# Expert products of layer 1, merged: two experts' key and value, or four experts' query, in one 512-column matmul and one PSUM bank

## The chip, the cores and the metric

The kernel runs on the 8 cores of one Trainium2 chip (two dies of four cores). Each core is given one of two batch elements and computes the output rows of two of its eight row tiles of 128; the cores don't talk to each other. The time of a run is the device time of the slowest core, in microseconds (us). One execution was also profiled, on the slowest of its cores.

## The reference

Two layers, each with a cross-attention block and a feed-forward block, on x of shape (2, 1024, 256). What the change touches is in the last block of layer 1: self-attention whose key, query and value projections are a mixture of 8 experts.

```python
n1 = _layernorm(x, ln1_w, ln1_b)
rw = _gating(n1.reshape(b * t, c), smha_sim, smha_gates, MIN_ATT).reshape(b, t, -1)   # 8 gate weights per row
q = jnp.einsum('btc,ech,bte->bth', n1, q_proj, rw)      # c = 256, h = 128, e = 8
k = jnp.einsum('btc,ech,bte->bth', n1, k_proj, rw)
v = jnp.einsum('btc,ech,bte->bth', n1, v_proj, rw)
# then causal attention over one head of 128, an output projection of 8 experts,
# and a mixture of 8 experts of feed-forward (gelu), with the same gating
```

The gating normalizes the rows, multiplies by a matrix of 8 columns, subtracts a sigmoid, ranks the eight logits and takes a softmax over the chosen ones.

## The kernel before

**Tiles.** A core holds all 1024 rows of its batch element as 8 tiles of 128 rows (`TILES`), in two halves of four (`CHUNKS`, the argument `c` of the stage functions), and two further tiles, numbers 8 and 9, with the rows that the core owns (`OWN`). Keys and values are computed for tiles 0 to 7 (256 columns: 128 of key, 128 of value), queries for tiles 8 and 9 alone (128 columns).

**A product** is the projection of one tile by one expert. On TensorE it is `mm3`: each operand is split in an upper and a lower float32r part, and for each of two halves of the contraction three matmuls are added up in one PSUM bank (upper by upper, upper by lower, lower by upper): six matmuls. The stationary operand is the turned, normalized tile (TRR its upper part, TRL or TRLO its lower), the moving one the weights of that expert (WQKVP, laid out per row as half, expert, columns of query, key, value). VectorE then multiplies the bank by the expert's gate weight per row and adds it to the tile's row of KV or QOWN: `tensor_scalar` for expert 0 (L2356), `scalar_tensor_tensor` for the others (L2359), each of which waits for the one before it.

**Banks and waits.** `late_bank` takes banks 4 to 7 in turn for the products; `wide` takes banks 0 to 3 for transposes, logits and the like. `claim` makes TensorE wait until the last reader of the bank is done, `filled` and `arrived` tell the reader that the last matmul is done, `released` and `drained` the other way round. So four products can be queued ahead of VectorE.

**Order.** All five engines walk the same list, `attention_plan()`, whose last part is `late_plan()`: each stage function yields operations with due times, `MOVES`, `SHIFTS` and `SPREADS` move them by hand-set amounts (`SPREADS` by an amount for each further operation of that name), and `timetable` sorts them. Every engine executes its share in that order and waits in place. The stages that matter here, for half 0 and then half 1:

- `gating`: layer norm statistics (`stat_x`, `lean`, `stat`, `center`, `scale`, on VectorE), transposes of the normalized tiles (`turn_n1`), the lower parts on VectorE (`lower`), selection of the own rows by matmuls (`take_rows`, `take_turned`), `logits`, the ranking (`gate`, L2031 on) and the softmax that gives the gate weights (`softmax`, up to L2077).
- `products`: for the four tiles of the half and then its own tile, eight products each, and `turn_qk`, a transpose of the finished key or query (L909), which waits for the last product of its tile.

The products of half 0 are due while the layer norm and gating of half 1 run; those of half 1 follow its softmax. After them come scores, softmax, values, output projection and the second mixture of experts, none of which can start before the last query is done. GpSimd splits the weights of that second mixture: W1 beside the gate of half 1, W2 only once the last product has been read off (it waits for `("qkv", TILES + OWN - 1, EXPERTS - 1)`); SyncE waits for the same to load WO.

Of the kernel before, what the change touches and what calls it, by code (L numbers as in the profile page):

```python
# [21 lines left out]
ALU = mybir.AluOpType  # L22
# [13 lines left out]
TILES = N // P  # L36
# [8 lines left out]
EXPERTS = 8  # L45
# [201 lines left out]
def timetable(stages):  # L247
# [5 lines left out]

WEIGHT_ORDER = range(EXPERTS)

CHAIN = {1: [("stat_x", 0)], 2: [("stat_x", 1)], 4: [("lean",)], 5: [("plain", 0)], 6: [("plain", 1)], 7: [("stat", 0)], 8: [("stat", 1)],
         9: [("center", 0)], 10: [("center", 1)], 12: [("scale", 0)], 13: [("scale", 1)], 14: [("turn_n1", 0), ("square", 0)],
         15: [("turn_n1", 1), ("square", 1)], 16: [("take_rows",)], 17: [("lower", 0)], 18: [("lower", 1)], 19: [("logits",), ("take_turned",)],
# [113 lines left out]
def products(c, t):  # L372


    tiles = (*range(4 * c, 4 * c + 4), TILES + c)
    for n, i in enumerate(tiles):
        for e in range(EXPERTS):
            yield t + 0.6 * (EXPERTS * n + e), ("product", i, e)
        yield t + 0.6 * (EXPERTS * n + EXPERTS + 2), ("turn_qk", i)


# [27 lines left out]
SPREADS = {("evac2", 0): 0.2, ("evac2", 1): 0.2, ("f1", 0): 0.3, ("f1", 1): 0.2, ("f2", 0): -2.0, ("f2", 1): -0.4,  # L409
         ("ffn_in", 0): 0.1, ("ffn_in", 1): -0.2, ("g2", 0): -0.5, ("g3", 1): -0.2, ("lin", 0): -0.2, ("lin", 1): -0.6,  # L410
         ("max2", 0): -0.3, ("max2", 1): 0.1, ("norm", 0): -1.1, ("norm", 1): 0.4, ("out2", 0): 0.1, ("out2", 1): -0.2,
         ("product", 1): 0.7, ("pv2", 0): 0.3, ("pv2", 1): -0.6, ("score2", 0): 0.2, ("t_lin", 0): -0.2, ("t_lin", 1): -0.4,
         ("t_xat", 0): 0.5, ("t_xat", 1): 1.7, ("turn_qk", 0): 1.5, ("turn_qk", 1): -1.8, ("w1", 0): -0.4,
         ("weights", 0): 0.9, ("wf1", 0): 0.9, ("wf2", 0): 0.5, ("xevac", 0): 0.7, ("xevac", 1): 0.1, ("xmax", 0): -0.6,
         ("xmax", 1): -0.5, ("xout", 0): 0.4, ("xout", 1): -0.1, ("xpv", 0): -0.2, ("xpv", 1): -0.2, ("xscore", 0): 0.1}
# [45 lines left out]
def build(nc, a, out):  # L461

    ctx = ExitStack()
    with ctx:
# [358 lines left out]
        def filled(ins, key):  # L823
            ins.then_inc(bank_full[uses[key][0]], 1)
# [8 lines left out]
        def drained(eng, key):  # L833

            eng.wait_ge(bank_free[uses[key][0]], uses[key][2])
# [33 lines left out]
        def _(pe):  # L869
# [34 lines left out]
            def qk_transposes(i, bank):  # L904

                claim(("qk1", i), [bank])
                drained(pe, ("qkv", i, EXPERTS - 1))
# [153 lines left out]
            for op, n, *at in attention_plan():  # L1061
# [232 lines left out]
                elif op == "out2":  # L1294
                    drained(pe, ("yv", n))
                    first = wide(1)
                    claim(("yo", n), [first])
                    for i in range(4):
                        ins = nc.tensor.transpose(PS[:, first, P * i:P * i + P], YOUT[n % 2][:, P * i:P * i + P], ident[:, :])  # L1299
                    filled(ins, ("yo", n))  # L1300
                elif op == "turn_n1":
                    for i in (4 * n + 2 * at[0], 4 * n + 2 * at[0] + 1):
                        gate_turn(0, i, wide(1))
                elif op == "logits":
                    gate_logits(0, n, wide(1))
                elif op == "turn_qk":
                    qk_transposes(n, wide(1))
                elif op == "product":
                    e = at[0]
                    key = ("qkv", n, e)  # L1310
                    if n == 0:
                        pe.wait_ge(wqkv_split, 1 + WEIGHT_ORDER.index(e))
                    if n >= TILES and e == 0:
                        pe.wait_ge(own_lower, n - TILES + 1)
                    bank = late_bank()
                    claim(key, [bank])
                    cols = slice(HA, 3 * HA) if n < TILES else slice(0, HA)
                    filled(mm3(PS[:, bank, 0:cols.stop - cols.start], lambda w, k: gate_part(0, w, n)[:, k],
                               lambda w, k: WQKVP[w][:, k, e, cols]), key)

# [72 lines left out]
        def _(sp):  # L1393
# [155 lines left out]
            arrived(sp, ("qkv", TILES + OWN - 1, EXPERTS - 1))  # L1549
            wload("wo", WO, "wo", "e p f -> p e f")  # L1550

            od = out.rearrange("(i p) d -> p i d", p=P)
# [291 lines left out]
        def _(dve):  # L1844
# [280 lines left out]
            for op, n, *at in attention_plan():  # L2125
# [219 lines left out]
                elif op == "gate":  # L2345
                    gate(0, n)
                elif op == "softmax":
                    gate_softmax(0, n)
                elif op == "product":
                    e = at[0]  # L2350
                    key = ("qkv", n, e)
                    arrived(dve, key)
                    dst = KV[:, n, :] if n < TILES else QOWN[:, n - TILES, :]
                    src, w = PS[:, uses[key][0], 0:(2 * HA if n < TILES else HA)], rw[:, 0, n, e:e + 1]
# [49 lines left out]
        def _(pool):  # L2404
# [144 lines left out]
                split(W2[:, e], W2P[0][:, e], W2P[1][:, e], w2_split)  # L2549

            loaded(pool, "w2")
            arrived(pool, ("qkv", TILES + OWN - 1, EXPERTS - 1))
            for e in range(EXPERTS - 1):
                split_w2(e)
            power("n2", CHUNKS)
# [71 lines left out]
```

## Time and profile before

| | us |
|---|---|
| time, median of 3 runs (lowest to highest) | 620.73 (618.47 to 622.38) |
| span of the profiled execution, slowest core (core 1) | 615.5 |
| spans of the eight cores | 604.8 to 615.5 |
| TensorE matmuls busy in that span | 492.8 (80%) |
| TensorE weight loads | 309.7 (50%) |
| VectorE | 349.9 (57%) |
| ScalarE | 233.6 (38%) |
| GpSimd | 180.0 (29%) |

The profiled execution has a span, from its first to its last instruction, and no device time of its own; the device time of a run holds the span and what lies around it. Busy shares are averages over the whole program. PE is TensorE's matmuls, PEld its weight loads, DVE VectorE, ACT ScalarE, POOL GpSimd. Matmuls overlap in their pipeline, so the duration of one is longer than the distance to the next; the spacing of starts tells what a matmul costs in a row of them.

### The profile page before, as it was taken

How to read it: one execution, taken by the hardware profiler on the slowest of the kernel's cores; microseconds unless marked ns; L12 is line 12 of the kernel's file. 1: busy time of each engine (PE TensorE's matmuls, PEld its weight loads, DVE VectorE, ACT ScalarE, POOL GpSimd, SP SyncE). 2: the span in 40 equal slices, each digit the busy share in tenths (PEclk: the TensorE clock that was granted, in tenths of full speed). 3: DMA queues.
4: the chain of work that ended last, by engine and by line, in shares of the span. 5: the costliest groups of instructions: out<-in, count | busy, mean ns of one | idle time of the engine just before them, and what ended most of it. 6: DMA issues, size and time to landing. Idle time of an engine off the chain costs nothing.

```text
span 615.5 us, 8571 instructions; the slowest of 8 cores (604.8 to 615.5 us)
## 1 busy us (share of the span) xinstructions
PE 492.8 (80%) x2988; PEld 309.7 (50%) x2988; DVE 349.9 (57%) x782; ACT 233.6 (38%) x518; POOL 180.0 (29%) x269
## 2 busy tenths in 40 slices
PE   5818889999998937789797874369798699798798
PEld 2304544344432314234585663234335699796688
DVE  2407957877771575256639475253642786863455
ACT  3502006667677721617616242044354013002172
POOL 2920113132323332402725312640220007206210
PEclk9757959999999985658989797596756899798989
DMA  8892910090200070910000007717006100002000
GB/s 232 200 186 74 208 29 2 2 180 2 41 2 3 1 143 19 212 21 18 0 1 2 1 0 244 115 65 94 4 1 224 49 2 1 1 2 68 1 0 19
DMA packets 30217, 37.96 MB, mean 62 GB/s; under 512 B 10314, under 2 KB 24544, under 8 KB 29536
## 3 DMA queue, kind: packets, MB, share of 16 engines
q1 hardware_dynamic: 29888, 34.28, 24.9%
q0 software_dynamic: 288, 3.15, 1.7%
q8 instruction: 24, 0.39, 0.3%
q14 instruction: 17, 0.14, 0.1%
HBM read 30.33 MB, written 6.79 MB: 60 GB/s over the span
## 4 chain that ended last, share of the span: by engine, by line
PE 59%; DVE 20%; DMA 7%; issue 6%; ACT 5%; SPq 2%; POOL 1%; DVEq 0%; ACTq 0%
PE PS L871 54%; DVE ARENA L2133 3%; DMA ARENA<-xq_parts 2%; ACT ARENA L1659 2%; DVE stats L1880 2%; DMA X<-in_x 2%; DVE H L1890 1%; DMA ARENA<-qk_parts 1%; DVE H L1898 1%; DVE H L1907 1%; PE PS L1056 1%; SPq L855 1%; DVE ARENA L2196 1%; PE PS L1299 1%; PE PS L1186 1%
## 5 line engine op out<-in xcount | busy, mean ns | idle before, releaser
L871 PE MATMUL PS<-ARENA 128*17 128x512 f32 (+12 forms) x840 | 143.7, 449 | 25.8 <-DMA ARENA<-qk_parts 14.4
L2133 DVE TENSOR_REDUCE ARENA<-PS 128x1 f32<-128x128 f32 (+7 forms) x128 | 90.2, 750 | 35.1 <-PE PS L871 34.3
L1659 ACT ACTIVATE ARENA<-PS 128x512 f32<-128x512 f32 (+3 forms) x192 | 82.1, 497 | 69.8 <-PE PS L871 69.1
L871 PEld LDWEIGHTS PS<-ARENA 128*17 128x17 f32 (+4 forms) x840 | 41.2, 99 | 97.9 <-issue 38.8
L2444 POOL TENSOR_TENSOR rstd<-var,halves 128x4 f32<-128x4 f32 (+1 forms) x17 | 18.2, 1070 | 175.5 <-DVE var L1885 96.1
L871 PE MATMUL PS<-WQKVP,TRR 128*128 128x256 f32 (+1 forms) x320 | 61.8, 296 | 7.0 <-DVE ARENA L2356 6.9
L2471 POOL TENSOR_SCALAR_AFFINE_SELECT ARENA<-ARENA 128x128 f32<-128x128 f32 x128 | 36.5, 296 | 94.1 <-ACT ARENA L1659 91.9
L871 PEld LDWEIGHTS PS<-WQKVP,TRR 128*128 128x128 f32 x320 | 53.2, 205 | 7.7 <-issue 4.8
L871 PE MATMUL PS<-ARENA,W 77*17 77x512 f32 (+2 forms) x152 | 47.7, 647 | 9.4 <-DMA ARENA<-W 6.7
L1570 ACT ACTIVATE H<-X,lean,rstd 128x256 f32<-128x256 f32 x32 | 16.7, 590 | 61.2 <-DVE lean L1875 61.2
L871 PE MATMUL PS<-WQKVP,TRL 128*128 128x256 f32 x128 | 38.0, 297 | 0.0
L871 PE MATMUL PS<-W,ARENA 96*128 96x77 bf16 x256 | 22.1, 242 | 15.1 <-DMA ARENA<-xq_parts 10.4
L2359 DVE SCALAR_TENSOR_TENSOR ARENA<-PS,rw,ARENA 128x256 f32<-128x256 f32 x56 | 27.1, 484 | 9.4 <-PE PS L871 6.8
L871 PEld LDWEIGHTS PS<-ARENA,W 77*17 77x17 f32 (+2 forms) x152 | 14.3, 146 | 32.9 <-issue 26.6
L871 PE MATMUL PS<-TR,W 128*128 128x512 f32 x48 | 28.7, 746 | 1.6 <-ACT TR L1666 0.9
L871 PEld LDWEIGHTS PS<-W,ARENA 96*128 96x128 bf16 x256 | 18.4, 126 | 22.5 <-issue 14.9
L871 PE MATMUL PS<-maskq,identb 128*128 128x128 bf16 x128 | 29.1, 233 | 0.0
L871 PEld LDWEIGHTS PS<-WQKVP,TRL 128*128 128x128 f32 x128 | 26.5, 207 | 0.0
L1056 PE MATMUL PS<-ident,H 128*128 128x128 f32 x48 | 10.9, 358 | 18.8 <-ACT H L1570 13.6
L871 PE MATMUL PS<-WF2P,HT 128*128 128x256 f32 x192 | 25.2, 294 | 0.0
L1734 ACT ACTIVATE ARENA<-PS 77x512 f32<-77x512 f32 x32 | 18.5, 592 | 17.2 <-PE PS L871 17.2
L871 PEld LDWEIGHTS PS<-WF2P,HT 128*128 128x128 f32 x192 | 24.7, 202 | 0.1
(275 smaller groups left out, 903.9 us busy)
## 6 DMA issues: line engine op xcount, KB each, us to landing
ARENA<-qk_parts SPq DMA_DIRECT2D x36, 128.0 KB, 7.5
ARENA<-in_w SPq DMA_DIRECT2D x2, 2048.0 KB, 10.6
ARENA<-in_wqkv POOLq DMA_DIRECT2D x2, 1536.0 KB, 13.6
ARENA<-in_wf SPq DMA_DIRECT2D x2, 1024.0 KB, 7.6
BC<-in_bcast SPq DMA_DIRECT2D x1, 1920.0 KB, 15.2
qk_parts<-ARENA SPq DMA_DIRECT2D x4, 384.0 KB, 5.7
ARENA<-qk_parts SPq DMA_DIRECT2D x4, 384.0 KB, 6.3
qk_parts<-ARENA SPq DMA_DIRECT2D x2, 768.0 KB, 5.4
```

The source lines that it names most:

```text
L855: eng.dma_start(YPACK[c][g][ROWS + r:ROWS + r + 1, :, :].rearrange("o h (t s) -> o (h t) s", s=P), ymparts[32 * g:32 * g + 32, c % 2, r, : ...
L871: return nc.tensor.matmul(o, lhsT, rhs, start=start, stop=stop, **kw)
L1056: ins = nc.tensor.transpose(PS[:, bank, P * k:P * k + P], H[:, i, P * k:P * k + P], ident[:, :])
L1186: ins = nc.tensor.transpose(PS[:, first, P * i:P * i + P], XOUT[n % 2][:, P * i:P * i + P], ident[:, :])
L1570: nc.scalar.activation(H[:, i, :], X[:, i, :], ACT.Identity, scale=rstd[:, i:i + 1], bias=lean[:, i:i + 1]).then_inc(plain_ready, 1)
L1659: ins = nc.scalar.activation(PROB[GRP * (step % 2) + j][:, 0:w], PS[:, uses[key][0], 0:w], ACT.Exp, scale=HD ** -0.5)
L1734: released(nc.scalar.activation(YPROB[GRP * (n % 2) + j], PS[0:T, uses[key][0], :], ACT.Exp, scale=HD ** -0.5), key)
L1880: ins = v.bn_stats(stats[:, i, :], src[:, i, :])
L2133: ins = v.tensor_reduce(negm[:, n % 2, TPB * j + st:TPB * j + st + 1], PS[:, bank:bank + 2, :].rearrange("p b s -> p (b s)")[:, 0:P * (st ...
L2359: ins = v.scalar_tensor_tensor(out=dst, in0=src, scalar=w, in1=dst, op0=ALU.mult, op1=ALU.add)
L2444: g.tensor_tensor(rstd[:, 4 * k:4 * k + w], var[:, 4 * k:4 * k + w], halves[:, 0:w], ALU.pow).then_inc(rstd_ready, 1)
L2471: g.affine_select(out=prob, in_=prob, compare_op=ALU.is_ge, fill=0.0, base=0, pattern=[[1, P]], channel_multiplier=-1).then_inc(cleared, 1)
```

## The change

A product becomes one of two experts for tiles 0 to 7 (2 x 256 columns) and of four experts for tiles 8 and 9 (4 x 128 columns), still in one bank and six matmuls. VectorE does the same operation per expert, each on its part of the bank; the bank is released after the last of them. Within a bank `link` orders the operations (a count that the instruction raises and VectorE waits for), across banks `drained`, as before. The due time of a merged product is that of its last expert, and the spacing added to the products of half 1 goes from 0.7 to 1.5 per product. Waits for the last product name the last part.

```diff
+def experts_of(i, part):
+    width = 2 if i < TILES else 4
+    return range(width * part, width * part + width)
+
+def parts_of(i):
+    return EXPERTS // len(experts_of(i, 0))
...
-        for e in range(EXPERTS):
-            yield t + 0.6 * (EXPERTS * n + e), ("product", i, e)
+        for part in range(parts_of(i)):
+            yield t + 0.6 * (EXPERTS * n + experts_of(i, part)[-1]), ("product", i, part)
...
-         ("product", 1): 0.7,
+         ("product", 1): 1.5,
...
                 elif op == "product":                                   # TensorE
-                    e = at[0]
-                    key = ("qkv", n, e)
+                    experts = experts_of(n, at[0])
+                    first, count = experts[0], len(experts)
+                    key = ("qkv", n, at[0])
                     if n == 0:
-                        pe.wait_ge(wqkv_split, 1 + WEIGHT_ORDER.index(e))
+                        pe.wait_ge(wqkv_split, 1 + max(WEIGHT_ORDER.index(e) for e in experts))
...
-                    filled(mm3(PS[:, bank, 0:cols.stop - cols.start], lambda w, k: gate_part(0, w, n)[:, k],
-                               lambda w, k: WQKVP[w][:, k, e, cols]), key)
+                    filled(mm3(PS[:, bank, :].rearrange("p (e f) -> p e f", e=count), lambda w, k: gate_part(0, w, n)[:, k],
+                               lambda w, k: WQKVP[w][:, k, first:first + count, cols]), key)
...
                 elif op == "product":                                   # VectorE
-                    if e == 0:
-                        ins = v.tensor_scalar(dst, src, w, None, ALU.mult)
-                    else:
-                        drained(dve, ("qkv", n, e - 1))
-                        ins = v.scalar_tensor_tensor(out=dst, in0=src, scalar=w, in1=dst, op0=ALU.mult, op1=ALU.add)
-                    released(ins, key)
+                    width = 2 * HA if n < TILES else HA
+                    if at[0] > 0:
+                        drained(dve, ("qkv", n, at[0] - 1))
+                    for e in experts:
+                        lo = width * (e - experts[0])
+                        src, w = PS[:, uses[key][0], lo:lo + width], rw[:, 0, n, e:e + 1]
+                        if e == 0:
+                            ins = v.tensor_scalar(dst, src, w, None, ALU.mult)
+                        else:
+                            ins = v.scalar_tensor_tensor(out=dst, in0=src, scalar=w, in1=dst, op0=ALU.mult, op1=ALU.add)
+                        if e == experts[-1]:
+                            released(ins, key)
+                        else:
+                            link(ins)
```

What the list's order becomes where it matters: in half 0, `turn_n1` of the second pair of tiles and `take_rows` of half 1 come before the first query part, and only that part stands between them and `logits`; the second query part follows `take_turned` and precedes `gate`. (Before, one query product stood between the two `turn_n1`, six followed `take_rows`, and one followed `take_turned`.) In half 1 all four `turn_qk` of tiles 4 to 7 follow the last query part; before, that of tile 4 came ahead of the last two query products.

## Rows read from the trace of the kernel before

**Rows 1.** The page: the chain that ended last, by engine and by line.

```profile
PE 59%; DVE 20%; DMA 7%; issue 6%; ACT 5%; SPq 2%; POOL 1%; DVEq 0%; ACTq 0%
...
PE PS L871 54%; DVE ARENA L2133 3%; DMA ARENA<-xq_parts 2%; ACT ARENA L1659 2%; DVE stats L1880 2%; DMA X<-in_x 2%; DVE H L1890 1%; DMA ARENA<-qk_parts 1%; DVE H L1898 1%; DVE H L1907 1%; PE PS L1056 1%; SPq L855 1%; DVE ARENA L2196 1%; PE PS L1299 1%; PE PS L1186 1%
```

**Rows 2.** That chain in order of time, 440 to 615: start, us, what, instructions.

```profile
486.93 8.92 PE PS L871 x60
...
499.41 0.40 DVE ARENA L2356
...
506.00 2.42 PE PS L871 x18
...
510.65 11.15 PE PS L871 x84
...
531.74 0.49 DVE ARENA L2356
532.28 25.72 PE PS L871 x204
...
559.46 0.36 DVE QOWN L2359
```

**Rows 3.** Timeline of TensorE, three stretches: start, us, engine, line, operation.

```profile
298.62 0.62 PE L871 MATMUL PS<-TRR,WF1P 128*128 128x512 f32 x2
...
299.30 0.62 PE L871 MATMUL PS<-TRR,WF1P 128*128 128x512 f32 x2
...
538.38 0.40 PE L871 MATMUL PS<-WQKVP,TRR 128*128 128x256 f32 x2
...
538.74 0.40 PE L871 MATMUL PS<-WQKVP,TRR 128*128 128x256 f32 x2
...
557.15 0.39 PE L871 MATMUL PS<-WQKVP,TRR 128*128 128x128 f32 x2
...
557.49 0.39 PE L871 MATMUL PS<-WQKVP,TRR 128*128 128x128 f32 x2
...
559.14 0.28 PE L871 MATMUL PS<-WQKVP,TRLO 128*128 128x128 f32 x1
```

**Rows 4.** Timeline of VectorE, 486 to 532.

```profile
499.90 3.43 DVE L2359 SCALAR_TENSOR_TENSOR ARENA<-PS,rw,ARENA 128x256 f32<-128x256 f32 x6
...
517.82 1.70 DVE L2359 SCALAR_TENSOR_TENSOR QOWN<-PS,rw,QOWN 128x128 f32<-128x128 f32 x4
...
523.72 0.34 DVE L2359 SCALAR_TENSOR_TENSOR QOWN<-PS,rw,QOWN 128x128 f32<-128x128 f32 x1
523.98 0.31 DVE L2031 TENSOR_SCALAR ssr<-ssr 128x4 f32<-128x4 f32 x1
```

**Rows 5.** Waits, 479 to 562: us in total, times, longest us.

```profile
POOL W2P L2431 <- PE PS L871: 31.8, 1, 31.8
...
DVE ARENA L2359 <- PE PS L871: 6.8, 26, 0.7
...
PE PS L909 <- DVE ARENA L2042: 2.4, 1, 2.4
```

**Rows 6.** TensorE by stretch: us, busy (instructions), granted clock, DMA share, GB/s.

```profile
441.50:473.50 32.00, 29.89 (x95) 0.50 0.19 68
482.40:486.90 4.50, 0.00 (x0) 1.00 0.00 0
...
499.00:506.00 7.00, 6.92 (x59) 1.00 0.00 0
522.70:525.00 2.30, 0.00 (x0) 1.00 0.00 0
525.10:528.30 3.20, 3.20 (x16) 0.50 0.00 0
530.00:532.20 2.20, 0.00 (x0) 0.94 0.00 0
532.20:535.20 3.00, 2.92 (x13) 0.50 0.00 0
```

More of the change, by code:

```diff
@@ L411 @@
          ("max2", 0): -0.3, ("max2", 1): 0.1, ("norm", 0): -1.1, ("norm", 1): 0.4, ("out2", 0): 0.1, ("out2", 1): -0.2,
-         ("product", 1): 0.7, ("pv2", 0): 0.3, ("pv2", 1): -0.6, ("score2", 0): 0.2, ("t_lin", 0): -0.2, ("t_lin", 1): -0.4,
+         ("product", 1): 1.5, ("pv2", 0): 0.3, ("pv2", 1): -0.6, ("score2", 0): 0.2, ("t_lin", 0): -0.2, ("t_lin", 1): -0.4,
          ("t_xat", 0): 0.5, ("t_xat", 1): 1.7, ("turn_qk", 0): 1.5, ("turn_qk", 1): -1.8, ("w1", 0): -0.4,
@@ L906, in qk_transposes @@
                 claim(("qk1", i), [bank])
-                drained(pe, ("qkv", i, EXPERTS - 1))
+                drained(pe, ("qkv", i, parts_of(i) - 1))
                 src = KV[:, i, 0:HA] if i < TILES else QOWN[:, i - TILES, :]
@@ L1308, in _ @@
                 elif op == "product":
-                    e = at[0]
-                    key = ("qkv", n, e)
+                    experts = experts_of(n, at[0])
+                    first, count = experts[0], len(experts)
+                    key = ("qkv", n, at[0])
                     if n == 0:
-                        pe.wait_ge(wqkv_split, 1 + WEIGHT_ORDER.index(e))
-                    if n >= TILES and e == 0:
+                        pe.wait_ge(wqkv_split, 1 + max(WEIGHT_ORDER.index(e) for e in experts))
+                    if n >= TILES and at[0] == 0:
                         pe.wait_ge(own_lower, n - TILES + 1)
@@ L1548, in _ @@
             load(sp, "w2", W2, a["w2"].rearrange("(m p) f -> p m f", p=P).rearrange("p (e k) f -> p e k f", k=KC))
-            arrived(sp, ("qkv", TILES + OWN - 1, EXPERTS - 1))
+            arrived(sp, ("qkv", TILES + OWN - 1, parts_of(TILES) - 1))
             wload("wo", WO, "wo", "e p f -> p e f")
@@ L2349, in _ @@
                 elif op == "product":
-                    e = at[0]
-                    key = ("qkv", n, e)
+                    experts = experts_of(n, at[0])
+                    key = ("qkv", n, at[0])
                     arrived(dve, key)
                     dst = KV[:, n, :] if n < TILES else QOWN[:, n - TILES, :]
-                    src, w = PS[:, uses[key][0], 0:(2 * HA if n < TILES else HA)], rw[:, 0, n, e:e + 1]
-                    if e == 0:
-                        ins = v.tensor_scalar(dst, src, w, None, ALU.mult)
-                    else:
-                        drained(dve, ("qkv", n, e - 1))
-                        ins = v.scalar_tensor_tensor(out=dst, in0=src, scalar=w, in1=dst, op0=ALU.mult, op1=ALU.add)
-                    released(ins, key)
+                    width = 2 * HA if n < TILES else HA
[12 more added lines that the diff above has]
+                            link(ins)
             for m in range(OWN):
@@ L2551, in _ @@
             loaded(pool, "w2")
-            arrived(pool, ("qkv", TILES + OWN - 1, EXPERTS - 1))
+            arrived(pool, ("qkv", TILES + OWN - 1, parts_of(TILES) - 1))
             for e in range(EXPERTS - 1):
```

## The prediction, as it was put on record

> **What bounds the kernel now.** I read the chain that ended last by engine, then the same chain in order of time over the stretch that holds the edited products, then TensorE's timeline for the spacing of matmuls by width, VectorE's for what one product costs there, then who waited for whom, and last the granted clock by stretch. TensorE carries 59% of the chain and the line of the matmul helper 54% [rows 1]. That is an average: the products run in two groups with different limits, and each has to be read by itself [rows 2].
>
> In the first group (tiles 0 to 3) four products are queued before their gate weights exist, and TensorE stands still from 482.4 to 486.9 with all four banks full [rows 6]. The chain is then on TensorE until 495.85 and from 499.41 to 506.00 on VectorE, which also does the second half's layer norm there; back to back a product costs it 3.43 / 6 = 0.57 us [rows 2, 4]. From 506.00 to 521.80 TensorE is the chain almost without a break: the last products, the row selection, the queries of the first own tile, logits and the second selection.
>
> Then comes the gate of the second half on VectorE, from 523.98 to 531.74 [rows 2, 4]; call its end R. TensorE again has four products queued, is held from 522.7 to 525.0 by a bank that the gate has to read first, and stands still from 530.0 to 532.2 [rows 5, 6]. From 532.28 to 559.46 all hangs on TensorE: 204 matmuls in 25.72 us and a little more, while VectorE waits for it, 6.8 us in 26 waits over both groups [rows 2, 5]. R to the end of the last query product is 559.46 + 0.36 - 531.74 = 28.08 us.
>
> **Part one: spacing of matmuls.** At full clock three 256-column matmuls start 538.74 - 538.38 = 0.36 us apart, 0.120 each; three 128-column ones 0.34, 0.113 each; three of 512 columns in the feed-forward, with the same operand type, 0.68, 0.227 each [rows 3]. So six merged matmuls cost 1.36 us, where two experts' twelve cost 1.44 and four experts' 24 query matmuls 2.72. The merged operand is cut into two or four runs in SBUF, which the feed-forward's is not, and no row has such a case: the bounds are 0.227 and no gain at all (0.240 and 0.453). I take 0.227, the row of the same width and type, and keep the other end as a rival.
>
> The 128-column row reads 0.113. [...]
>
> **Part two: twice the depth.** A bank now holds two experts, so the same four banks hold eight. TensorE can finish four more products ahead of R: from about 524.4, with some 3 us at half clock as now, 24 merged matmuls end at about 531.4, close to R. Four products, 24 x 0.120 = 2.88 us, move off the path into a wait. The wait at 530.0 shrinks with it, and the fall of the clock that came after it (0.50 from 532.2 to 535.2, [rows 6]) should not come; it held 13 or 14 matmuls at an estimated 0.213 (twice the columns' time at full clock), 14 x 0.093 = 1.3 us.
>
> **Part three: from R to the end.** Gains: four products done early 2.88; no second fall 1.3; the other 24 products as 72 matmuls of 0.227 instead of 144 of 0.120, 17.28 - 16.34 = 0.94; eight query products as 12 of 0.227 instead of 48 of 0.113, 5.42 - 2.72 = 2.70. Losses: TensorE's first bank comes free after two VectorE operations, 0.54 + 0.57 = 1.11 us behind R, where it was 532.28 - 531.74 = 0.54. And the last four experts of the query sit in one bank, so VectorE has four operations left after the last matmul, and some of the four before. Four query operations took 1.70 with GpSimd at work [rows 4]; I use 1.64. TensorE ends at R + 1.11 + 14 x 1.36 = R + 20.15. VectorE gets the first query bank at about R + 19.0, needs 2 x 1.64 and ends at R + 22.3. That tail is 2.15, where it was 559.82 less 559.14 + 0.11 [rows 3], so 0.57. Sum: 2.88 + 1.3 + 0.94 + 2.70 - 0.57 - 1.58 = 5.7 us. VectorE alone needs 32 x 0.57 + 8 x 0.41 = 21.5 us behind R, so it is next by 0.8. Within a bank the change puts a link where the wait on the operation's own release stood, of the same kind: a spacing of 0.57 against a duration of 0.49 [rows 2, 4]. Its cost lies between -0.08 and +0.08; I take 0.
>
> **Part four: first group and gate.** Up to the last normalization VectorE does the same work in nearly the same order, one product less ahead of it: 0.5 us. TensorE, eight products ahead instead of four, reaches the transposes of the normalized rows some 3 us before VectorE has them and waits. I expect the clock to fall after that wait as it did after 525.0 and 532.2 [rows 6], which makes the last part of tile 3 slower (1.36 to about 2.6) and eats the 0.5. Six queries ahead of the second selection (36 x 0.113 = 4.07) become one merged part (1.36): 2.7 us earlier. VectorE then has four query operations (1.64) instead of one (0.34, [rows 4]) between that selection and the gate: 1.3 later. GpSimd's weight split runs beside the gate either way; up to 0.5 more may overlap. R moves by -2.7 + 1.3, then +0.3 with the fall or -0.8 without, then 0 to +0.5: between -2.2 and +0.4 with all bounds. I take 0.9 earlier.
>
> **What hides, and what follows.** The transposes of tiles 4 to 7 all come after the last product now (one came earlier): some 0.45 us, covered by the 2.15 that VectorE still works, and no more than that if the cover is gone. GpSimd's split of the second expert weights and the load of the output weights on SyncE's queue wait for the last product; they move with it, and GpSimd had waited 31.8 us there [rows 5].
>
> **Sum.** On this core 5.7 + 0.9 = 6.6 us; on a core whose clock does not fall the second time, 1.3 less. I take 6.1. The profiled execution spans 615.5 and the median of the runs is 620.7, so 5.2 us lie around the span and stay: 620.7 - 6.1 = 614.6 us.
>
> **The rivals.** (1) VectorE gives much of it back: the links cost their 0.08 (22 behind R, 1.8 less the 0.8 of slack: 1.0), the gate comes no earlier (0.9), and the 2.15 us wait at the end lets the clock fall over the 3.3 us of scores that follow (up to 1.6). The gain is then 2 to 4 us: 617 to 619. For it: falls did follow waits of 2.3 and 2.2 us [rows 6]. Against: the link is of the kind that is there now.
>
> (2) The merged matmul is no faster than its parts, because of its cut operand. The terms 0.94, 2.70 and the 2.7 ahead of the gate go, and about 0.5 us of gain is left: 620. Against: [rows 3].
>
> (3) Slower: the clock stays low through the products. It did so on this core from 441.5 to 473.5, at 0.50 with TensorE busy 29.89 of 32 us [rows 6]. A merged part then takes twice 1.36 less a little, 2.6. Five on the path (1.24 each) eat the 6.1 us, and from the sixth on the change is slower; with nine it is 5 us, 626, and with all 14 behind R 11 us, 632. It would come from TensorE's more frequent short waits for banks, as it now outruns VectorE in the first group. Against: paced by banks from 499 to 506 the clock read 1.00 [rows 6]. The Trainium skill, page "TensorE: Matmul & The Clock Gate", section "A second HAM failure mode: psum-queue depth-cycling", tells of a kernel whose small waits from cycling through banks made the clock swing between its two levels; the row from 499 to 506 does not bear that out here.
>
> (4) More than forecast: no fall ahead of the second normalization and R 2.2 earlier, 8 us or a little more: 610 to 612.5.
>
> **How the numbers follow.** Forecast 0.56 (612.5 to 616.7), rival 1 0.23, rival 2 0.06, rival 3 0.07, rival 4 0.08. A measurement of this kernel can tell about 1%, 6.2 us, and the forecast lies on that edge. Faster by over 1%: rival 4 and a little over half of the forecast, 0.41. Slower: rival 3 and a little for what I do not see, 0.08. Within 1%: the rest, 0.51. The range takes in rivals 1 and 2 and most of 4: 610.5 to 620.5.
>
> **What would show each step.** Merged matmuls 0.227 us apart at full clock; TensorE filling four banks ahead of each gate; no fall of the clock within the second group; R about 1 us earlier against the first product; R to the last query product in 22 to 23 us, with TensorE done some 2 us before VectorE. The prediction is wrong if merged matmuls are more than 0.24 apart, if VectorE paces the second group, or if the granted clock reads 0.50 for long behind R.

## The result and the profile after

| us | before | after |
|---|---|---|
| time, median of 7 runs each, run together | 618.47 (616.11 to 622.38) | 611.50 (609.83 to 615.35) |
| span of the profiled execution, slowest core | 615.5 (core 1) | 610.0 (core 2) |
| spans of the eight cores | 604.8 to 615.5 | 597.3 to 610.0 |

The ratio is 0.9893 (95% interval 0.9859 to 0.9927): 6.6 us less by the ratio, 7.0 by the medians. In a second comparison it was 0.9914 (0.9881 to 0.9948). Before's median was 620.73 over the three runs of the prediction and is 618.47 over these seven; 2.3 of the 3.1 us by which the forecast of 614.6 lies above 611.5 are that. On the chip that ran the filled wait, the query behind the gate, the other last tile and the late splits, most executions were disturbed, so that for these four the marks of the table below decide and not the ratio.

The share of TensorE in the chain is one point less than in [rows 1]; an average again says little.

```profile
PE 58%; DVE 20%; DMA 7%; issue 6%; ACT 5%; SPq 2%; POOL 1%; DVEq 0%; ACTq 0%
```

The chain of core 2 in order of time answers to [rows 2] (start, us, what, instructions). I use four marks from here on: A, the first product operation of group 1 on VectorE (486.99 on this core); G, the start of the gate of half 1 (the reading of the row norms, `ssr`); R, the first product operation of group 2; E, the end of the last product operation (of the query, but where half 1 ends on another tile).

```profile
510.48 10.35 PE PS L883 x60
...
522.37 0.37 DVE ssr L2044
...
523.43 1.25 DVE ARENA L2057
...
525.68 1.18 DVE ARENA L2063
...
530.76 0.49 DVE ARENA L2374
531.28 0.50 DVE ARENA L2376
531.82 19.58 PE PS L883 x78
551.42 0.36 DVE QOWN L2374
...
554.19 0.36 DVE QOWN L2376
```

R to E is 554.55 - 530.76 = 23.8 us, against 28.1 on core 1 of before. The 204 small matmuls are 78 wide ones, and eight VectorE operations now stand behind them where there was one.

TensorE's timeline: two rows of three merged matmuls, and the waits around the gate (what ended an idle time stands in brackets).

```profile
523.45 0.44 PE L921 MATMUL PS<-ident,ARENA 128*128 128x128 f32 x2 [2.41 <-DVE ARENA L2055]
...
529.09 0.39 PE L883 MATMUL PS<-WQKVP,TRL 128*128 128x512 f32 x1
531.82 1.10 PE L883 MATMUL PS<-WQKVP,TRR 128*128 128x512 f32 x2 [2.35 <-DVE ARENA L2376]
...
540.34 0.62 PE L883 MATMUL PS<-WQKVP,TRR 128*128 128x512 f32 x2
...
541.02 0.62 PE L883 MATMUL PS<-WQKVP,TRR 128*128 128x512 f32 x2
```

541.02 - 540.34 = 0.68 for three, 0.227 each, exactly the feed-forward's spacing in [rows 3]; the cut operand costs nothing. The four banks are full at 529.5, and TensorE again stands still for 2.35 us until VectorE frees one.

TensorE by stretch (length, busy, granted clock), to be read beside [rows 6]:

```profile
503.00:506.70 3.70, 1.82 (x9) 1.00 0.00 0
506.80:510.40 3.60, 3.60 (x15) 0.68 0.00 0
523.00:526.50 3.50, 3.05 (x15) 1.00 0.00 0
530.60:533.00 2.40, 1.18 (x3) 0.79 0.00 0
533.00:536.00 3.00, 3.00 (x9) 0.60 0.00 0
536.00:551.50 15.50, 15.50 (x70) 1.00 0.01 2
```

The clock still falls to half behind R. On this core it no longer falls after the wait at 523.45, which is as long as the one of [rows 5]. On cores 1 and 3 it does. There TensorE fills its banks later, waits at R for 1.08 us (core 3) or not at all (core 1), and has no half clock between R and E. Core 3, within the gate and at R (523.03 on that core):

```profile
515.10:518.50 3.40, 2.78 (x8) 0.51 0.00 0
```
```profile
524.08 0.73 PE L883 MATMUL PS<-WQKVP,TRR 128*128 128x512 f32 x2 [1.08 <-DVE ARENA L2376]
```

The table below gives the marks for all cores of every profiled kernel, read from VectorE's timeline, and the tail: E less the end of the last product matmul. "Fall" means that TensorE ran at half clock on products, behind R or, in the kernels with late splits, just ahead of it.

| us | A to G | G to R | A to R | R to E, no fall (cores) | R to E, fall (cores) | tail | E to end |
|---|---|---|---|---|---|---|---|
| before | 37.7 | 7.76 | 45.4 | 26.75 (4) | 28.04 (4) | 0.39 | 55.4 to 56.1 |
| after | 35.2 | 8.5 | 43.77 | 22.2 to 22.4 (2) | 23.8 (6) | 1.79 | 54.4 to 56.2 |
| after, again | 35.3 | 8.5 | 43.77 | 22.2 to 22.4 (4) | 23.8 (4) | 1.79 | 54.4 to 56.1 |
| narrow matmuls | 36.3 | 7.5 | 43.75 | 25.46 (8) | | 1.55 | 55.9 to 56.7 |
| key, value only | 36.7 to 38.2 | 6.2 to 7.5 | 44.2 to 44.4 | 23.6 to 24.6 (8) | | 0.39 | 54.9 to 56.4 |
| query only | 35.2 | 9.5 | 44.7 | | 26.8 to 27.2 (8) | 1.79 | 55.4 to 56.3 |
| two banks | 37.0 | 9.0 | 46.0 | | 27.6 to 28.0 (8) | 1.78 | 54.9 to 55.5 |
| filled wait | 35.3 | 8.5 | 43.77 | 22.2 (6), 22.9, 24.1 | | 1.79 | 55.5 to 58.1 |
| query behind gate | 33.8 | 9.2 | 43.0 | 23.56 (2) | 25.05 (2) | 1.66 | 55.4 to 55.9 |
| other last tile | 35.3 | 8.5 | 43.77 | 21.4 to 21.6 (3) | 23.0 to 23.1 (5) | 1.04 | 54.7 to 56.4 |
| late splits | 33.7 | 5.73 | 39.4 | 22.2 (4) | 23.6 (4) | 1.80 | 54.6 to 56.0 |
| early splits | 37.6 to 39.0 | 5.73 | 43.4 to 44.7 | 22.2 (6) | 23.6 (2) | 1.80 | 54.8 to 55.7 |
| late splits, other last tile | 33.7 | 5.73 | 39.4 | 21.45 (2) | 22.87 (6) | 1.04 | 55.8 to 56.2 |
| before with late splits | 36.7 | 5.73 | 42.4 | 26.75 (8) | | 0.39 | 55.8 to 56.1 |

Where one value stands, most cores lie within 0.2 us of it; in before, query only and the three kernels with late splits one to three cores are 0.2 to 1.7 us later at G. Of the query behind the gate the table has the four cores 0, 1, 3 and 5; on the other four A to R is 43.0 to 43.7 and R to E 23.6 to 25.4. From A to the end the mean of the eight cores went from 128.67 to 122.34, 6.3 us: 1.7 at R, 4.0 from R to E (27.4 to 23.4), 0.65 behind E (55.8 to 55.1). In the second run of the changed kernel the mean is 121.98, so two profiles of one kernel can differ by 0.4 us here.

### The profile page after: what moved, and what is told of

It reads as the page before. It is cut to its first block, busy times and chain, and to the rows that moved or that the text cites. A ratio compares the mean times of both kernels' runs of the same rounds, so it can differ in the third digit from the quotient of the medians.

```text
span 610.0 us, 7994 instructions; the slowest of 8 cores (597.3 to 610.0 us)
## 1 busy us (share of the span) xinstructions
PE 486.9 (80%) x2723; PEld 292.5 (48%) x2724; DVE 350.9 (58%) x782; ACT 233.9 (38%) x518; POOL 179.9 (29%) x269
## 3 DMA queue, kind: packets, MB, share of 16 engines
q1 hardware_dynamic: 29888, 34.28, 25.4%
## 4 chain that ended last, share of the span: by engine, by line
PE 58%; DVE 20%; DMA 7%; issue 6%; ACT 5%; SPq 2%; POOL 1%; DVEq 0%; ACTq 0%
PE PS L883 53%; DVE ARENA L2146 3%; DMA ARENA<-xq_parts 2%; DMA X<-in_x 2%; ACT ARENA L1672 2%; DVE ARENA L2376 2%; DVE stats L1893 2%; DMA ARENA<-qk_parts 1%; PE PS L1068 1%; DVE H L1903 1%; DVE H L1911 1%; DVE H L1920 1%; SPq L867 1%; PE PS L1198 1%; DVE ARENA L2209 1%
## 5 line engine op out<-in xcount | busy, mean ns | idle before, releaser
L883 PE MATMUL PS<-ARENA 128*17 128x512 f32 (+12 forms) x840 | 145.6, 455 | 26.0 <-DMA ARENA<-qk_parts 15.3
L2146 DVE TENSOR_REDUCE ARENA<-PS 128x1 f32<-128x128 f32 (+7 forms) x128 | 90.2, 750 | 35.2 <-PE PS L883 34.4
L1672 ACT ACTIVATE ARENA<-PS 128x512 f32<-128x512 f32 (+3 forms) x192 | 82.2, 497 | 68.5 <-PE PS L883 67.7
L883 PE MATMUL PS<-WQKVP,TRR 128*128 128x512 f32 x144 | 48.0, 416 | 4.8 <-DVE ARENA L2376 4.8
L883 PEld LDWEIGHTS PS<-WQKVP,TRR 128*128 128x128 f32 x144 | 28.1, 199 | 11.6 <-DVE ARENA L2376 5.9
L883 PE MATMUL PS<-TR,W 128*128 128x512 f32 x48 | 30.7, 790 | 1.6 <-ACT TR L1679 0.9
L2376 DVE SCALAR_TENSOR_TENSOR ARENA<-PS,rw,ARENA 128x256 f32<-128x256 f32 x56 | 27.1, 484 | 5.5 <-PE PS L883 3.3
L883 PEld LDWEIGHTS PS<-W,ARENA 96*128 96x128 bf16 x256 | 18.5, 126 | 23.5 <-issue 16.1
L883 PE MATMUL PS<-WQKVP,TRL 128*128 128x512 f32 x64 | 26.2, 410 | 0.0
L883 PE MATMUL PS<-WF2P,HT 128*128 128x256 f32 x192 | 25.4, 296 | 0.0
L2480 POOL TENSOR_TENSOR HT<-ARENA,HT 128x512 fp32r<-128x512 f32 x16 | 22.4, 1428 | 6.2 <-ACT HT L1711 6.2
```

The costliest lines, as they stand in the source:

```text
L883: return nc.tensor.matmul(o, lhsT, rhs, start=start, stop=stop, **kw)
L1672: ins = nc.scalar.activation(PROB[GRP * (step % 2) + j][:, 0:w], PS[:, uses[key][0], 0:w], ACT.Exp, scale=HD ** -0.5)
L2146: ins = v.tensor_reduce(negm[:, n % 2, TPB * j + st:TPB * j + st + 1], PS[:, bank:bank + 2, :].rearrange("p b s -> p (b s)")[:, 0:P * (st ...
L2480: g.tensor_tensor(HT[1][f], HTF[(FCH * c + f) % 3], HT[0][f].bitcast(F32), ALU.subtract).then_inc(ht_ready, 1)
```

## The experiments

**Width or depth.** The same banks, order and operations, but six matmuls per expert.

```diff
-  filled(mm3(PS[:, bank, :]..., lambda w, k: WQKVP[w][:, k, first:first + count, cols]), key)
+  for e in experts:
+      lo = width * (e - first)
+      ins = mm3(PS[:, bank, lo:lo + width], ..., lambda w, k: WQKVP[w][:, k, e, cols])
+  filled(ins, key)
```

> The changed kernel with its banks, its order and its VectorE work, but each expert's six matmuls issued by themselves again (256 columns for key and value, 128 for the query), two or four experts side by side in a bank. A is the first VectorE product of the first group, R the end of the second half's gate (first product of the second group), E the end of the last query product; the changed kernel has A to R 43.8 us and R to E 22.2 to 23.8 us. Theory of the prediction (the widths count for themselves, 0.94 and 2.70 us behind R, 1.4 ahead of the second selection): R to E 25.4 or 25.6, up to 1.5 more where the clock falls behind R; A to R 45.0 to 45.2; about 4.5 us above the changed kernel, near 616, ratio to the kernel before 0.996. Rival (the depth of the banks and the new order make the gain, the width of a matmul counts for nothing): the changed kernel's segments, ratio 0.989.

616.51 us, ratio 0.9955 (0.9923 to 0.9986). Its chain from TensorE's start on group 2 to the last query (core 2, R at 524.60):

```profile
518.92 29.61 PE PS L883 x237
548.55 0.36 DVE QOWN L2380
...
549.71 0.36 DVE QOWN L2380
```

On this core and four others TensorE has no wait left at R, on three it is 1.4 us, and on all eight the clock stays up between R and E. R to E is 25.46, so on cores without a fall depth gave 26.75 - 25.46 = 1.3 and width 25.46 - 22.2 = 3.3. TensorE's last product matmul ends at R + 26.36 before, + 23.91 here, + 20.40 after: 2.5 and 3.5 less, and the tail takes back 1.2 and 0.2. But A to R is 43.75, the same to 0.02 as with wide matmuls, although the gate begins 1.0 us later (36.3 against 35.2). Something else than the moment at which the gate begins sets R.

**One part alone.** Two experts per key and value product with single queries, and the reverse.

```diff
-    width = 2 if i < TILES else 4
+    width = 2 if i < TILES else 1
```
```diff
-    width = 2 if i < TILES else 4
+    width = 1 if i < TILES else 4
...
-         ("product", 1): 1.5,
+         ("product", 1): 0.7,
```

> Only key and value are merged (two experts in a matmul and a bank); the query goes back to one expert of 128 columns a bank, and with it its place in the order. Theory of the prediction: behind R the query takes 48 x 0.113 = 5.4 us of TensorE again, but VectorE has one operation left at the end, so R to E is 1.06 + 16.3 + 5.4 + 0.6 = 23.4 us, 1.2 above the changed kernel; six query products stand ahead of the second selection again, so A to R is about 45.0; in all 2 to 3 us above the changed kernel, ratio to before 0.993. Rival (merging the query gains nothing, its four VectorE operations in a row give it all back): segments as in the changed kernel or shorter, ratio 0.988.

> Only the query is merged (four experts in a matmul and a bank); key and value go back to one expert a bank, so four products are queued ahead of R and not eight. Theory of the prediction: A to R nearly as in the changed kernel, 43.8 to 44.3, as the shorter query part ahead of the second selection is what moved R; R to E 26.9, or 25.6 where the clock doesn't fall behind R; about 4 us above the changed kernel, ratio to before 0.996. Rival (the depth moves R, since TensorE gets to the second half's transposes earlier): A to R stays at 45.0 or more, ratio 0.998.

Key and value alone: 613.29 us, 0.9932 (0.9896 to 0.9968). Query alone: 617.62, 0.9979 (0.9953 to 1.0006). Most of the gain lies in key and value: they bring R to E down to 23.6 to 24.6 with no tail. With wide queries as well it is 22.2 on cores without a fall, 1.4 to 2.4 less, although they bring a tail of 1.79. A to R is 44.2 to 44.4 and 44.7: each alone gives part of what both give.

**Two banks instead of four.**

```diff
-                    bank = late_bank()
+                    bank = 4 + late_bank() % 2
```

> The changed kernel, with the products on two of the four banks, so that four products instead of eight can be queued, at full width. Theory of the prediction (depth is worth four products behind R): A to R 43.8 as before this edit, VectorE being the pace there; R to E 22.3 + 2.7 = 25.0, up to 1.5 more where the clock falls behind R; 2.7 to 3 us above the changed kernel, ratio to before 0.994. Rival (depth is worth nothing, VectorE has the time): R to E 22.2 to 23.8, ratio 0.989. A second rival (two banks stall TensorE at every product): R to E 27 or more.

617.76 us, 0.9997 (0.996 to 1.0034): nothing left of the gain. TensorE's waits ahead of R and behind it (core 3; us in total, times, longest):

```profile
PE PS L883 <- DVE ARENA L2376: 6.1, 4, 5.2
...
PE PS L883 <- DVE ARENA L2376: 4.1, 1, 4.1
```

The wait behind R is 4.1 us (after: 2.3) and the half clock behind it lasts 5.0 to 5.9 us by stretches of 0.25 us (after: 3.4). R to E came out where the second rival had it, 27 or more, but not by its mechanism: TensorE waits once behind R and not at every product. Two wide products fewer ahead of R (2.7) and what the longer half clock costs, about half of 5.3, added to 22.2 make 27.6, by my estimate. That A to R grows by 2.2 us I had not expected: depth also counts in group 1, where VectorE now waits 2.9 us in all for TensorE (core 3) and ends its layer norm at A + 24.3 instead of A + 21.8.

**Does the wait make the clock fall?** Eight matmuls on values that nobody reads, ahead of the first product of tile 5, fill TensorE's wait at R.

```diff
+                    if (n, at[0]) == (5, 0):
+                        spare = wide(1)
+                        claim(("idle", 2), [spare], 0, 0)
+                        busy(8, spare)
                     bank = late_bank()
```

> Changed kernel with eight 512-column matmuls on values that nobody reads, put on TensorE ahead of the first product of tile 5, so that its wait for the first bank of the second group (2.35 us on core 2) is filled. A is the first product operation of group 1 on VectorE, R that of group 2, E the last query operation. Theory a (the wait causes the fall of the clock behind R): no half clock between R and E, R to E 22.2 to 22.4 on all cores instead of 23.8 on six of eight, E to the end unchanged at 54.4 to 55.5, some 1.5 us less in all. Theory b (a fall is due somewhere and only moves): R to E 22.2 to 22.4, but E to the end 56.1 to 56.2, as on the two cores of the changed kernel that had no fall behind R; the time stays within 0.5 us of the changed kernel. Theory c (the fall has another cause): R to E stays at 23.8.

TensorE on core 0, and its clock by stretch behind R and behind E (550.0):

```profile
526.32 1.90 PE L883 MATMUL PS<-identb 128*128 128x512 bf16 x8
528.83 0.73 PE L883 MATMUL PS<-WQKVP,TRR 128*128 128x512 f32 x2 [0.61 <-DVE ARENA L2380]
```
```profile
530.50:533.00 2.50, 2.50 (x12) 1.00 0.00 0
...
553.00:556.00 3.00, 1.62 (x8) 1.00 0.01 5
556.00:559.00 3.00, 2.15 (x10) 0.64 0.00 0
```

The wait is 0.61 instead of 2.35, no core has half clock between R and E, and R to E is 22.2 on six cores: the wait does bring the fall. But on those six R to the end is 77.7 to 78.5, mean 78.2; the two runs of the changed kernel have 77.2 to 79.3 on eight cores, means 78.6 and 78.2. Of the 1.6 us won ahead of E at most 0.4 is left at the end, within the 0.5 of theory b. On four of the six the fall comes after another wait, in the scores, as on core 0; on the other two not until 46 us behind R. The two other cores ran at half clock within the gate, and there the fill costs: R to the end is 81.0 and 82.2. Ratio 0.9884 (0.9723 to 1.0045), too wide to tell.

**What sets R.** GpSimd splits W1 in 16 instructions from A + 23.5 to A + 39.8, in the changed kernel and with narrow matmuls alike (before: A + 25.4 to 41.5), and R follows the end of the last by 3.9 us in all three. The splits stand behind `ssr`, GpSimd's row norms, which wait for ScalarE's squares of the normalized rows (L1600, now L1613). Before (core 1), then changed (core 2):

```profile
510.75 1.01 POOL L2438 TENSOR_TENSOR ssr<-ss,halfp 128x4 f32<-128x4 f32 x1 [10.26 <-ACT BC L1600]
511.71 0.61 POOL L2431 CAST W1P<-ARENA 128x512 fp32r<-128x512 f32 x1
...
526.24 1.57 POOL L2432 TENSOR_TENSOR W1P<-ARENA,W1P 128x512 fp32r<-128x512 f32 x1
```
```profile
509.55 1.01 POOL L2458 TENSOR_TENSOR ssr<-ss,halfp 128x4 f32<-128x4 f32 x1 [8.98 <-ACT BC L1613]
510.51 0.61 POOL L2451 CAST W1P<-ARENA 128x512 fp32r<-128x512 f32 x1
```

So the change moved the splits by way of the layer norm, which VectorE ends at A + 21.8 instead of A + 23.4. It has one product fewer ahead of it, its waits for TensorE (0.46 and 0.20 us) are gone, and two products of one bank take 1.00 us where two took 1.07:

```profile
489.24 1.07 DVE L2359 SCALAR_TENSOR_TENSOR ARENA<-PS,rw,ARENA 128x256 f32<-128x256 f32 x2
```
```profile
489.80 1.00 DVE L2376 SCALAR_TENSOR_TENSOR ARENA<-PS,rw,ARENA 128x256 f32<-128x256 f32 x2
```

With key and value merged alone the norm ends and the splits begin as early as in the changed kernel, with the query merged alone as late as before. VectorE and GpSimd of the changed kernel (core 2), side by side:

```profile
510.69 4.28 DVE L2037 TENSOR_TENSOR TRL<-BC,TRR 128x256 fp32r<-128x256 f32 x4
...
523.43 1.24 DVE L2057 TENSOR_TENSOR ARENA<-ARENA,ssr 128x32 f32<-128x32 f32 x1
...
525.25 0.42 DVE L2062 TENSOR_TENSOR tmp<-ARENA 128x256 f32<-128x256 f32 x1
525.60 1.26 DVE L2063 TENSOR_SCALAR ARENA<-ARENA 128x32 f32<-128x32 f32 x1
```
```profile
523.34 1.28 POOL L2452 TENSOR_TENSOR W1P<-ARENA,W1P 128x512 fp32r<-128x512 f32 x1
524.56 0.61 POOL L2451 CAST W1P<-ARENA 128x512 fp32r<-128x512 f32 x1
525.25 1.57 POOL L2452 TENSOR_TENSOR W1P<-ARENA,W1P 128x512 fp32r<-128x512 f32 x1
```

L2057 begins at 523.43, behind a split that began at 523.34, and ends at 524.67 where the split ends at 524.62. L2063 ends at 526.86, the split at 526.82. L2062 began with the split and is not longer; the split is, 1.57 instead of 1.28. Whichever comes second waits for the other. Two tests: begin the gate earlier, or take the splits away from it.

```diff
+            later = 59 if (i, part) == (TILES, 1) else 0
-            yield t + 0.6 * (EXPERTS * n + experts_of(i, part)[-1]), ("product", i, part)
-        yield t + 0.6 * (EXPERTS * n + EXPERTS + 2), ("turn_qk", i)
+            yield t + 0.6 * (EXPERTS * n + experts_of(i, part)[-1]) + later, ("product", i, part)
+        yield t + 0.6 * (EXPERTS * n + EXPERTS + 2) + (63 if i == TILES else 0), ("turn_qk", i)
```

> Changed kernel with the second part of tile 8's query put behind the last product of tile 4 on TensorE and VectorE (its transpose with it), so that four query operations (1.5 us) and 12 matmuls less stand ahead of the gate of half 1. Theory of the prediction (what stands ahead of the gate sets R): A to R falls by about 1.5 us, from 43.8 to about 42.3, R to E grows by the same. Theory of GpSimd (the gate's operations are held while GpSimd splits W1, and end some 3.9 us after its last split whenever they begin): the gate is as much longer as it begins earlier, A to R stays at 43.7 to 43.9, R to E grows by 0 to 1.5, and the time is 0 to 1.5 us worse than the changed kernel's.

A to G fell by 1.4, A to R by 0.77: between the two theories. VectorE's gate there (core 0) shows why:

```profile
527.71 1.26 DVE L2064 TENSOR_SCALAR ARENA<-ARENA 128x32 f32<-128x32 f32 x1
...
530.08 1.17 DVE L2068 TENSOR_TENSOR ARENA<-ARENA,gsm 128x32 f32<-128x32 f32 x1
```

Begun earlier, the gate meets one split more, which now holds L2068 (0.19 undisturbed). R is 2.85 us behind the last split, not 3.9: not a fixed distance, but what is left of the gate when the last split ends. R to E is 1.3 longer, for the moved query, so nothing is won.

The other test puts the splits behind the first product of tile 4:

```diff
                             drained(pool, ("yo", XSTEPS - 1))
+                            drained(pool, ("qkv", 4, 0))
                         split(W1[:, :, n, :], W1P[n][0], W1P[n][1], w1_split)
```

> Changed kernel with GpSimd's eight splits of W1 put behind the first product of tile 4 (a wait for that bank's release), so that they run beside the products of half 1 and not beside its lower parts and its gate. Theory of GpSimd: VectorE's operations with two inputs in SBUF are held by a split for up to its length; without it the four lower parts take 1.4 us as in half 0 instead of 4.3, the gate 5.8 as in half 0 instead of 8.5, and A to R falls from 43.8 to between 38.3 and 41.0. Products have one input in SBUF and the other in PSUM: if only operations with two inputs in SBUF are held, R to E stays at 22.2 to 23.8, and the time is 606 to 609. Rival a (the split holds the products as well): eight splits of 2.1 us beside 22 us of products, R to E grows by 2 to 5 us and the time is 610 to 612. Rival b (the gate's length comes from its own work or from TensorE): A to R stays at 43.8.

VectorE (core 3), the same operations as above:

```profile
510.90 1.42 DVE L2037 TENSOR_TENSOR TRL<-BC,TRR 128x256 fp32r<-128x256 f32 x4
...
521.76 0.20 DVE L2057 TENSOR_TENSOR ARENA<-ARENA,ssr 128x32 f32<-128x32 f32 x1
...
522.56 0.17 DVE L2063 TENSOR_SCALAR ARENA<-ARENA 128x32 f32<-128x32 f32 x1
...
526.63 0.48 DVE L2374 TENSOR_SCALAR ARENA<-PS,rw 128x256 f32<-128x256 f32 x1
```

The lower parts take 1.42 instead of 4.28, the gate 5.73 instead of 8.5, and A to R is 39.4: 4.3 us less. Now the splits run beside products, and those aren't held. The first and the last split:

```profile
527.80 0.61 POOL L2451 CAST W1P<-ARENA 128x512 fp32r<-128x512 f32 x1 [17.03 <-DVE ARENA L2376]
...
541.96 1.29 POOL L2452 TENSOR_TENSOR W1P<-ARENA,W1P 128x512 fp32r<-128x512 f32 x1
```

The product operations behind R by group (busy, mean ns), first the changed kernel, then the one with late splits:

```profile
L2376 DVE SCALAR_TENSOR_TENSOR ARENA<-PS,rw,ARENA 128x256 f32<-128x256 f32 x28 | 13.6, 484 | 4.2 <-PE PS L883 3.3
```
```profile
L2376 DVE SCALAR_TENSOR_TENSOR ARENA<-PS,rw,ARENA 128x256 f32<-128x256 f32 x28 | 13.6, 484 | 4.0 <-PE PS L883 3.1
```

The Trainium skill, page "SBUF — State Buffer", section "Who interferes with whom", says that a VectorE instruction with two SBUF inputs contends with a GpSimd instruction that reads SBUF, that `tensor_scalar` can enter modes that do too, that one with at most one SBUF input outside those modes doesn't, and that the second to issue waits. The rows agree with each: L2057 (two inputs), L2063 (a tensor_scalar), L2376 (one bank, one SBUF input).

Ratio 0.9853 (0.9666 to 1.0041), too wide to tell. The splits can also go ahead, where GpSimd is idle too:

```diff
+def early_splits():
+    for at in attention_plan():
+        if at[0] != "w1" or at[1] == EXPERTS - 1:
+            yield at
+        if at in (("stat_x", 1, 1), ("stat", 1, 1)):
+            for e in (range(0, 3) if at[0] == "stat_x" else range(3, EXPERTS - 1)):
+                yield "w1", e
...
-                for op, n, *at in attention_plan():          # GpSimd
+                for op, n, *at in early_splits():
```

> Changed kernel with seven of GpSimd's eight splits of W1 put ahead: three behind its operation for the lean statistics of half 1 (about A + 6), four behind that for the second norm (about A + 13), the last where it was. The lower parts and the gate of half 1 then meet one split at most: 1.4 to 2.5 us and 5.7 to 6.9 us. But the center and scale operations of the norm (two inputs in SBUF, 8 of 0.44 us) meet the splits instead. Theory of the held operations: each of these waits up to 1.3 us for a split, so A to G grows by 2 to 6 us ahead of the lower parts and A to R lies between 40 and 45, above the 39.4 that the late splits gave. Rival (a split delays VectorE only through the gate's small operations, not through any with two inputs): A to R about 39.5 as with the late splits.

611.2 us, 0.9906 (0.9873 to 0.9938): no better than the changed kernel. The gate is free (5.73), but G comes 2.4 to 3.7 us later, since the splits meet the norm instead. The place counts, not only the gate.

**The kernel before with late splits.** The same added line.

> Kernel before with GpSimd's splits of W1 put behind the first product of tile 4. If the splits are what held its gate too, G to R is 5.7 as in half 0 (7.8 before), and the lower parts 1.4 (3.4 before). A to G then goes by the work ahead of the gate: 36 to 37.7, A to R 41.7 to 43.4 (45.4 before), R to E unchanged at 26.7 to 28.1; the time 2 to 4 us less than before's. The change is then worth 2.3 to 4.0 us in A to R beside this kernel (39.4 with both) where it was worth 1.7. Rival (the late splits help only the merged products): A to R 45.4.

614.54 us, 0.9961 (0.9931 to 0.999). A to R is 42.4. With the splits out of the way the change is worth 42.4 - 39.4 = 3.0 us at R, where it was worth 1.7 with them.

**The tail.** Half 1 in another order, so that a pair of key and value comes last.

```diff
-    tiles = (*range(4 * c, 4 * c + 4), TILES + c)
+    tiles = (*range(4 * c, 4 * c + 4), TILES + c) if c == 0 else (4, 5, 6, TILES + c, 7)
...   # GpSimd and SyncE
-    arrived(..., ("qkv", TILES + OWN - 1, parts_of(TILES) - 1))
+    arrived(..., ("qkv", TILES - 1, parts_of(0) - 1))
```

> Changed kernel with half 1 in the order tiles 4, 5, 6, own tile 9, tile 7, so that a pair of key and value is the last bank and not four experts of a query. If VectorE's tail behind the last product matmul is what four query operations and the ones before them cost, R to E is shorter by 1.0 us (22.8 with a fall behind R, 21.3 without) and A to R unchanged at 43.8. Rival: VectorE sets the pace behind R anyway (32 x 0.51 + 8 x 0.38 = 19.4 us and the first bank), then R to E is shorter by less than 0.4. E is here the last product operation.

The end of group 2 in its chain (core 0):

```profile
524.96 20.99 PE PS L883 x84
545.97 0.49 DVE ARENA L2376
```

The tail is 1.04 instead of 1.79 and R to E 0.75 shorter, a little less than the 1.0 expected. R to the end is 77.8 us in the mean, against 78.6 and 78.2 in the two runs of the changed kernel. The difference is 0.4 to 0.8, and those two differ by 0.4: how much of the 0.75 stays is not shown. Ratio 0.9902 (0.9842 to 0.9962).

**Both together, beside the changed kernel.**

> Changed kernel with the splits of W1 behind the first product of tile 4 and half 1 in the order 4, 5, 6, own tile 9, tile 7. If both effects add: A to R 39.4, the tail of VectorE behind the last product matmul 1.04 instead of 1.80, R to E 21.4 or 23.0 by the clock, together 4.4 + 0.75 us less than the changed kernel: 606 to 607. If the clock gives the second back: 607 to 608, with E to the end longer by 0.5 to 1.

> The changed kernel once more, beside the ones above: A to R 43.8, R to E 22.2 or 23.8, a time of 610 to 613, ratio to the kernel before 0.986 to 0.993. If the late splits were worth nothing, it lies within 0.5 us of them; if they are worth what A to R shows, 4 to 5 us above.

606.40 us (604.77 to 608.00), ratio 0.9839 (0.9809 to 0.9869), and 610.39 (608.71 to 615.89), 0.9914 (0.9881 to 0.9948). The intervals don't meet: 4.0 us by the medians. This version beats both kernels. The late splits carry it: A to the end is 118.4 us in the mean here and 118.0 with the late splits alone, so that the shorter tail adds nothing that these profiles show. E to the end is 0.7 us longer instead.

## Why the prediction was right, and where it was not

**Spacing**, part one: right, 0.227 us, and the time that it is worth, 0.94 + 2.70 = 3.64, measured as 3.5 on TensorE (narrow against wide, R + 23.91 against R + 20.40). The Trainium skill, page "TensorE: Matmul & The Clock Gate", section "Back-to-back issue gap", gives the columns over 2.4 GHz plus 2.5 ns as the gap of an isolated matmul, by estimate 56 ns at 128 columns and 216 at 512, and for a stream of matmuls that each load their weights about 81 and 131 ns. By the first pair four queries in one matmul would save next to nothing, by the second more than half of the time; the rows read 113 and 227 ns for this operand type, half, and the measurement decides.

**Depth**, part two: four products ahead of R, 2.88 less 0.57 for the later first bank, 2.3: measured 2.5. That the wait at R shrinks and the clock fall goes with it failed on six cores of eight. The wait was 2.2 us [rows 6] and is 2.35 there, because these cores no longer have the "some 3 us at half clock" within the gate that part two took as given: TensorE fills the banks sooner, by R - 1.3, and the fall comes behind R. On cores 1 and 3, whose clock did fall within the gate, the step held: a wait of 1.08 us or none, no fall behind R, and R to E of 22.4 and 22.2 where 22.3 was forecast. With narrow matmuls, where the wait is at most 1.4 us, it held on all eight. Four of before's cores had no fall behind R to begin with. Nor was the term of 1.3 us to be had in full: with the wait filled the fall came later, and at most 0.4 us was left at the end.

**R to E**, part three: forecast 5.7 on a core with a fall, measured 28.04 - 23.8 = 4.2; the 1.5 that are missing are the fall. Without a fall in either kernel the forecast is 4.4 and the measurement 26.75 - 22.2 = 4.55. TensorE's end at R + 20.15 was 20.40, the tail 2.15 was 1.79. The links cost nothing, they gain: two operations of one bank start 0.52 us apart, where two started 0.59 apart before. My 0.57 divided the 3.43 us of six operations by six, although there are only five distances between them. In the tail a linked operation starts every 0.39 us.

**First group and gate**, part four: R came 1.7 us earlier, where I took 0.9 between -2.2 and +0.4. The terms that I listed add up to between -2.2 and -0.6, so the upper bound and the middle were off. The measured value is within either, but the mechanism was wrong. The layer norm, where I gave VectorE 0.5 us and took it back for a fall of the clock, ended 1.6 us earlier. The gate begins 2.4 earlier (I had 1.1 to 2.2) and takes 0.8 longer (I allowed 0.5). "GpSimd's weight split runs beside the gate either way" hid what decides: the split holds VectorE, and as long as it runs an earlier gate is a longer gate. R moved by 1.7 us because the splits began 1.9 earlier. The 2.7 us of queries ahead of the selection were real work off the path, and what the width saved there the splits took back: 1.0 us at G, 0 at R. The fall of the clock ahead of the second normalization came on four cores (0.68 from 506.8 on core 2) and cost nothing: A to R is 43.77 on cores with and without it.

**The rivals.** VectorE giving the gain back (1) happened in two places, the gate that swallows its head start and the tail, but the tail was in the sum. No gain from width (2) fell with the spacing. A clock that stays low (3) didn't come: no half clock between R and E for longer than 3.4 us. The time of (4) was met, by the lower base and not by its mechanism, since R was not 2.2 earlier.

So the forecast gain of 6.1 us (5.7 + 0.9, less 0.5 for cores without a fall) and the measured 6.6 (4.5 to 8.7) agree by errors that cancel: by the means of the cores R to E gave 4.0 and not 5.2, R gave 1.7 and not 0.9, and 0.65 came behind E, where I had expected nothing: the cores with a fall behind R have less half clock there (54.4 to 55.5 against 56.1 to 56.2).

## What to carry to other kernels

Merge matmuls to the full width of a bank where narrow ones follow one another at a spacing that hardly shrinks with their columns (0.120 us at 256 and 0.113 at 128 here), and count the tail that the wider last bank leaves to its reader. Before costing a head start for an engine, look at what each operation of the stage takes elsewhere in the same trace: 1.42 against 4.28 us for the same four operations showed a lock with GpSimd that was worth 4.3 us at R, two thirds of the whole change, for one line. A fall of the clock that follows one wait is not a gain to be booked for removing that wait; look at the time to the end.

## What the hardware showed beyond that

A 128x32 VectorE operation of 0.17 to 0.20 us took up to 1.27 when it met a GpSimd subtraction of 1.26 to 1.58. In the ten profiles with the splits beside the gate, all 163 of these operations that took over 0.6 us ended 0.03 to 0.05 us behind such a subtraction; VectorE's products from PSUM went on at 484 ns each beside the same splits. A wait of TensorE of nearly the same length was followed by half clock in one place (2.35 us at R) and not in another (2.41 us at G), and which of the two it was differed between cores that run the same program: at R on six cores, within the gate on the two others. Nor does the longer wait decide: at R in the kernel before, the four cores that waited 2.33 to 2.37 us had the fall, the four that waited 2.50 to 2.63 did not.
